# The first batch's scores and softmax in two halves of 128 tokens, and two batches' statistics ahead of the gates

## The chip, the cores and the metric

The kernel runs on one core of one Trainium2 chip. The metric is the device time in microseconds; the time before is 343.84 us, the median of 3 runs (343.61 to 345.21).

## The reference

One layer of a gated cross-attention block with a mixture-of-experts feed-forward, for 16 batches of 256 tokens with 128 features. All arrays are float32, and each batch has its own context of 1601 rows of 128 features.

```
q = layernorm(x) @ Wq.T + bq ;  k = ctx @ Wk.T ;  v = ctx @ Wv.T + bv
probs = softmax(q @ k.T / sqrt(128))                  # over 1601 context rows
x = x + tanh(g_xattn) * ((probs @ v) @ Wo.T + bo)
h = layernorm(x)
expert = argmax(h @ router_w.T)                       # top 1 of 8, score = sigmoid(max)
x = x + tanh(g_ffn) * (swiglu_expert(h * score) + swiglu_shared(h))
```

## The kernel before

The key projection is folded into the query (m_qk, c_qk) and the value and output projections into one matrix (w_vo, b_vo), so that each batch multiplies with its raw context twice: `scores` (L1135) gives for each of 12 full chunks of 128 context rows a 128x256 tile (context row by token) in PSUM, and `weigh` (L1167) multiplies the exponentials with the context rows. The 12 chunks fill the six banks of ps_s, two chunks to a bank; the thirteenth chunk of 65 rows is `scores_last` (L1147), which writes the left half of the bank ps_q. The right half of ps_q (ps_small) serves in turn the transposed x (`turn_x`, L1120), the query (`query`, L1131), the turned maxima (`turn_max`, L1157) and the spread maxima (`spread`, L1163). The bank ps_o takes the products of `weigh`, and at the start the products of the folded matrices (L1305 to L1308).

The softmax of a batch goes so. ScalarE copies bank 0 to `tops` (`keep_tops`, L575); VectorE takes the maximum with banks 1 to 4 (`more_tops`, L760), folds to 256 columns (`fold_tops`), takes in bank 5 and the last chunk (`last_tops`, L772); TensorE turns the result; VectorE reduces it to the negated maximum of each token (`negated_max`, L783); ScalarE puts it on a diagonal (`spread_diagonal`, L580), TensorE spreads it over the partitions, and ScalarE keeps it as `less_max` (L587). VectorE then adds it to all scores out of PSUM (`less_last`, `less`, L789 to L799), and ScalarE takes the exponentials in place (`exponential_last`, `exponential`, L567 to L573). A bank of ps_s can be overwritten by the next batch's scores when `less` has read it.

Each engine runs an order written out by hand, `step(b, ...)`, once for each batch (`over_batches`, L219: batches 0 to 4 alone, then a loop of 4 turns of two batches, then the rest). In step b, TensorE makes the scores of batch b, with the transposed x and the query of batch b + 1 between them, and then weighs batch b - 1. ScalarE in step b takes the exponentials of batch b - 1, with `keep_xn_t(b + 1)` (L544) behind the fourth of the full banks and `keep_query(b + 1)` (L547) behind the fifth. The semaphores count: `less_done` 7 to a batch, `scores_done` 7, `max_step` 8, `exp_done` 7.

Batch 0 has no batch before it: nothing can be weighed while its softmax is made, and there TensorE runs fillers (`idle`, L1113, products of a bf16 matrix of ones) at L1286, L1292 and L1299, 56 in all. At the start, VectorE computes `statistics(0)`, `statistics(1)`, the folded matrices, then waits for the gates (ScalarE's tanh of two numbers that come with row_in), forms w_vo, b_vo and ones_r (L916 to L922), and converts four small integer tables (L923 to L931). All loads of x and the context go through SyncE's queue in the order of L268 to L281.

Of the kernel before, what the change touches and what calls it, by code (L numbers as in the profile page):

```python
# [14 lines left out]
def flamingo_layer(nc, x, ctx_t, ctx_n, ctx_tail, weights, bias_row, expert_gu, expert_down, shared_gu, shared_down, out):  # L15
# [6 lines left out]
    BANK = 512  # L22
# [35 lines left out]
    with ctx:  # L58
# [3 lines left out]
        def pb(name, shape, dt=F32):  # L62
# [109 lines left out]
        ps_small = ps_q[:, T * 128:2 * T * 128]  # L172
        ps_place = ps_small[:, 0:T * E].rearrange("p (t e) -> p t e", e=E)
# [18 lines left out]
                 "xn2_lo_ready w_down_in w_gu_in w_hi_ready w_lo_ready x_hi_ready x_lo_ready xs_turned gu_done silu_ready hid_ready hid_turned hid_t_ready down_done y_kept out_ready pool_out_ready stored "  # L192
                 "gate_done up_done wide_silu wide_hid wide_down wide_added last_added").split()
# [43 lines left out]

        def splits(b):

            return type(b) is not int or b == 4  # L240
# [26 lines left out]
        def _(sp):  # L267
            sp.dma_start(X[:, 0:2, :, :], x[0:2].rearrange("b (p t) d -> p b t d", t=T)).then_inc(S["ld_x"], 16)  # L268
            sp.dma_start(w_in[:, :], weights).then_inc(S["ld_w"], 16)
            sp.dma_start(ctx_raw[0][:, 0:NK], ctx_t[0]).then_inc(ctx_t_in[0], 16)  # L270
# [6 lines left out]
            sp.dma_start(X[:, 2:4, :, :], x[2:4].rearrange("b (p t) d -> p b t d", t=T)).then_inc(S["ld_x_next"], 16)  # L277
# [100 lines left out]
        def _(pool):  # L378
# [29 lines left out]
            def reciprocal_std(b, par):  # L408
# [4 lines left out]
                wait(pool, "veps_ready", b + 1)  # L413
                pool.tensor_tensor(rstd[:, par, :], mv[:, par, :, 1], powers[:, 0, :], ALU.pow).then_inc(S["rstd_ready"], 1)
# [70 lines left out]
            def step(b, half, par, has):  # L485
                if has(-4):
                    scale_rows(b - 4, half - 2, par)
                if starting(b):
                    reciprocal_std(2, 0)
# [10 lines left out]
                if has(3):  # L500
                    reciprocal_std(b + 3, 1 - par)
# [5 lines left out]
            number_rows()  # L507
            pool.wait_ge(S["fold_ready"], 4)
# [32 lines left out]
        def _(act):  # L541
# [25 lines left out]
            def exponential_last(b, par):  # L567
                wait(act, "less_done", PARTS * b + 1)
                act.activation(probs_t[par][0:KR, KF, :, :], probs_t[par][0:KR, KF, :, :], ACT.Exp).then_inc(S["exp_done"], 1)

            def exponential(b, par, k):
                wait(act, "less_done", PARTS * b + k + 2)
# [49 lines left out]

            def step(b, half, par, has):
                if has(-1):
# [6 lines left out]
                if has(0):  # L631
                    keep_tops(b)
                if type(b) is int and b == 1:
                    normalize(2, 0)
# [20 lines left out]
                if has(2) and not starting(b):  # L655
# [87 lines left out]
        def _(dve):  # L743
# [122 lines left out]

            def step(b, half, par, has):
                if has(-1):
# [30 lines left out]
                if starting(b):  # L899
                    dve.wait_ge(S["ld_x_next"], 16)  # L900
                    statistics(2, 0)
                if type(b) is int and b == 1:
                    dve.wait_ge(S["ld_x_rest"], 16)
                if has(3):
                    statistics(b + 3, 1 - par)

# [8 lines left out]

            dve.wait_ge(S["gates_ready"], 1)  # L916
# [6 lines left out]
            dve.tensor_copy(rank_f[:, :, :], rank_i[:, :, :]).then_inc(S["rank_ready"], 1)  # L923
            dve.wait_ge(S["region_clear"], 1)
            dve.tensor_copy(region_top[0:1, :, :], region_i[0:1, :, :]).then_inc(S["rank_ready"], 1)
            dve.tensor_copy(slot_f[:, :, :], slot_i[:, :, :]).then_inc(S["rank_ready"], 1)
            dve.wait_ge(S["rank_ready"], 3)
            dve.tensor_tensor(up_to[:, :, :], rank_f[:, 0, :].rearrange("p (o f) -> p o f", o=1).to_broadcast([128, E, E]),
                              rank_f[:, 0, :].rearrange("p (e o) -> p e o", o=1).to_broadcast([128, E, E]),
                              ALU.is_ge).then_inc(S["rank_ready"], 1)  # L930
            dve.wait_ge(S["rank_ready"], 4)  # L931
# [178 lines left out]
        def _(pe):  # L1110
# [9 lines left out]
            def turn_x(b):  # L1120
# [3 lines left out]
                wait(pe, "less_done", PARTS * (b - 2) + 1)  # L1124
# [365 lines left out]
```

## Time and profile before

| | |
|---|---|
| median of 3 runs | 343.84 us (343.61 to 345.21) |
| the profiled execution's own time | 344.66 us |
| its span | 342.9 us |
| TensorE busy | 331.4 us, 97% |
| VectorE busy | 255.4 us, 74% |
| ScalarE busy | 198.2 us, 58% |
| GpSimd busy | 172.4 us, 50% |
| mean granted clock of TensorE | 0.998 |

The span is from the first to the last instruction; the profiled execution took 1.76 us more than its span. Busy time counts the fillers as well. A float32 product appears as two matmul records.

### The profile page before, as it was taken

The numbers are of one execution on the slowest core, as the hardware profiler recorded it, in microseconds if no ns is written. First come the engines' busy times: TensorE is split into PE (matmuls) and PEld (weight loads), VectorE is DVE, ScalarE is ACT, GpSimd is POOL, SyncE is SP. The second block draws the span as 40 slices with busy tenths as digits, with TensorE's granted clock in tenths as the row PEclk, the third lists the DMA queues.
The fourth block names the chain that finished last, engine by engine and source line by source line (L and its number), as shares of the span: only waits on it lengthen the run. The fifth ranks groups of instructions, "written<-read, shape, count | busy, mean of one in ns | idle before, by whom it ended". The sixth has DMA issues, their size and how long they took to land.

```text
span 342.9 us, 8815 instructions
## 1 busy us (share of the span) xinstructions
PE 331.4 (97%) x2328; PEld 296.5 (86%) x2329; DVE 255.4 (74%) x774; ACT 198.2 (58%) x512; POOL 172.4 (50%) x310
## 2 busy tenths in 40 slices
PE   7989999999999999999999999999998999999995
PEld 6779899898998999989989999888786888888884
DVE  2686877978889888888798877974685666676456
ACT  3355765866859658677586674666322554555420
POOL 6332042375665755756557435335740566666742
PEclk9999999999999999999999999999999999999999
DMA  6990624617347165172461642300541233322167
GB/s 210 300 302 8 193 54 139 203 53 239 109 132 230 42 203 164 74 237 79 158 209 41 196 125 85 106 8 17 154 79 46 79 88 86 88 81 77 55 230 268
DMA packets 45611, 44.97 MB, mean 131 GB/s; under 512 B 3088, under 2 KB 40096, under 8 KB 45584
## 3 DMA queue, kind: packets, MB, share of 16 engines
q1 hardware_dynamic: 42736, 39.70, 37.6%
q0 software_dynamic: 2272, 4.67, 4.2%
q10 hardware_dynamic: 576, 0.26, 0.4%
q8 instruction: 13, 0.21, 0.3%
q14 instruction: 14, 0.11, 0.1%
HBM read 36.87 MB, written 7.76 MB: 130 GB/s over the span
## 4 chain that ended last, share of the span: by engine, by line
PE 85%; DVE 5%; issue 3%; POOL 2%; DMA 2%; ACT 1%; DVEq 0%; SPq 0%; POOLq 0%; ACTq 0%
PE ps_o L1178 25%; PE ps_s L1142 23%; PE ps_s L1430 5%; PE ps_s L1400 3%; PE ps_s L1401 3%; PE ps_s L1402 3%; PE ps_s L1415 3%; PE ps_q L1133 2%; PE ps_o L1192 2%; PE ps_q L1222 2%; PE ps_q L1155 2%; DMA sorted_x<-xs,row_new 2%; PE ps_s L1246 2%; DVE probs_t_all L796 2%; PE ps_o L1186 1%
## 5 line engine op out<-in xcount | busy, mean ns | idle before, releaser
L1178 PE MATMUL ps_o<-ctx_rows_all,probs_t_all 128*128 128x129 f32 (+1 forms) x832 | 100.3, 274 | 0.0
L1178 PEld LDWEIGHTS ps_o<-ctx_rows_all,probs_t_all 128*128 128x128 f32 (+1 forms) x832 | 98.1, 191 | 1.7
L1142 PE MATMUL ps_s<-q_t,ctx_raw 128*128 128x256 f32 x384 | 95.2, 380 | 0.7 <-DVE probs_t_all L796 0.4
L1142 PEld LDWEIGHTS ps_s<-q_t,ctx_raw 128*128 128x128 f32 x384 | 68.3, 190 | 7.9 <-issue 1.0
L573 ACT ACTIVATE probs_t_all<-probs_t_all 128x512 f32<-128x512 f32 x96 | 59.2, 623 | 2.6 <-DVE probs_t_all L796 2.5
L796 DVE TENSOR_TENSOR probs_t_all<-ps_s,less_max 128x512 f32<-128x512 f32 x96 | 58.7, 677 | 0.0
L530 POOL DMA_INDIRECT token_y<-y_sorted,numbers x39 | 37.7, 967 | 34.6 <-DVE y_sorted L1078 18.2
L482 POOL DMA_INDIRECT sorted_x<-xs,row_new x32 | 32.8, 1025 | 40.5 <-DVE row_new L865 34.7
L766 DVE TENSOR_TENSOR tops<-ps_s,tops 128x512 f32<-128x512 f32 x64 | 43.9, 686 | 3.9 <-PE ps_s L1142 1.6
L584 ACT ACTIVATE spread_max<-ident,neg_max 128x128 fp32r<-128x128 f32 x32 | 11.1, 394 | 35.0 <-DVE neg_max L786 35.0
L728 ACT ACTIVATE ctx_raw<-ps_s 128x256 f32<-128x256 f32 x39 | 14.9, 383 | 28.3 <-PE ps_s L1402 28.3
L1072 DVE TENSOR_TENSOR ctx_raw<-ps_s,ctx_raw 128x256 f32<-128x256 f32 x39 | 16.5, 424 | 14.0 <-ACT ctx_raw L728 13.8
L1430 PE MATMUL ps_s<-ctx_rows_all,ctx_raw 128*128 x156 | 24.1, 277 | 0.0
L456 POOL TENSOR_TENSOR X<-X,b_vo 128x256 f32<-128x256 f32 (+1 forms) x16 | 11.7, 735 | 20.9 <-ACT xn L556 19.2
L1430 PEld LDWEIGHTS ps_s<-ctx_rows_all,ctx_raw 128*128 128x128 f32 x156 | 20.5, 191 | 0.3
L442 POOL TENSOR_TENSOR xn_lo<-xn_new,xn_hi 128x256 fp32r<-128x256 f32 (+1 forms) x16 | 12.0, 747 | 16.1 <-ACT xn_hi L609 14.7
L679 ACT ACTIVATE silu_wide<-ps_s 128x512 f32<-128x512 f32 x16 | 9.5, 598 | 18.3 <-PE ps_s L1230 15.8
L1400 PE MATMUL ps_s<-w_gu_hi,x_hi 128*128 x39 | 18.9, 484 | 0.6 <-DVE ctx_raw L1072 0.6
L778 DVE TENSOR_TENSOR tops_q<-ps_s,tops_q 128x256 f32<-128x256 f32 x32 | 13.6, 424 | 3.2 <-PE ps_s L1142 0.7
L1415 PEld LDWEIGHTS ps_s<-ident,ctx_raw 128*128 128x128 f32 x78 | 10.6, 140 | 6.1 <-issue 0.7
L1401 PE MATMUL ps_s<-w_gu_lo,x_hi 128*128 x39 | 15.4, 396 | 0.0
L556 ACT ACTIVATE xn<-X,shift,rstd 128x128 f32<-128x128 f32 (+1 forms) x32 | 13.9, 482 | 2.7 <-POOL shift L418 2.7
(170 smaller groups left out, 650.9 us busy)
## 6 DMA issues: line engine op xcount, KB each, us to landing
ctx_raw<-ctx_t SPq DMA_DIRECT2D x16, 800.5 KB, 6.0
ctx_rows_all<-ctx_n SPq DMA_DIRECT2D x16, 768.0 KB
x_sorted<-sorted_x SPq DMA_DIRECT2D x39, 64.5 KB
w_raw<-expert_gu SPq DMA_DIRECT2D x8, 256.0 KB, 4.4
probs_t_all<-token_y SPq DMA_DIRECT2D x4, 512.0 KB, 5.4
out<-X SPq DMA_DIRECT2D x7, 256.0 KB, 2.8
X<-x SPq DMA_DIRECT2D x1, 1536.0 KB, 10.5
token_y<-y_sorted,numbers POOLq DMA_INDIRECT x39, 2.2
```

What stands on the lines that cost most here:

```text
L482: pool.indirect_dma_start(sorted_x[:, :], bass.IndirectOffsetOnAxis(row_new[par][:, t:t + 1], 0), xs[par][:, t, :], None).then_inc(scatter ...
L530: pool.indirect_dma_start(token_y[:, :], bass.IndirectOffsetOnAxis(numbers[:, j:j + 1], 0), y_sorted[j % DEPTH][:, :], None).then_inc(y_ou ...
L573: act.activation(probs_t[par][:, 2 * k:2 * k + 2, :, :], probs_t[par][:, 2 * k:2 * k + 2, :, :], ACT.Exp).then_inc(S["exp_done"], 1)
L766: dve.tensor_tensor(tops[:, :], ps_s[:, k * BANK:(k + 1) * BANK], tops[:, :], ALU.max).then_inc(S["max_step"], 1)
L796: dve.tensor_tensor(probs_t[par][:, 2 * k:2 * k + 2, :, :].rearrange("p c t q -> p c (t q)"), ps_s[:, k * BANK:(k + 1) * BANK].rearrange(" ...
L1072: dve.tensor_tensor(hid[j][:, :], ps_gu[j][:, FF:2 * FF], silu[j][:, :], ALU.mult).then_inc(S["hid_ready"], 1)
L1142: last = pe.matmul(ps_s[:, c * T * 128:(c + 1) * T * 128], ctx_raw[par][:, c * 128:(c + 1) * 128], q_t[par][:, :], start=True, stop=True)
L1178: last = pe.matmul(ps_o[:, t * A:(t + 1) * A], probs_t[par][0:n, c, t, :], ctx_rows[par][0:n, c, :], start=(c == 0), stop=(c == KC - 1))
L1400: pe.matmul(ps_gu[j], x_hi[j][:, :], w_gu_hi[:, cols], start=True, stop=False)
L1401: pe.matmul(ps_gu[j], x_hi[j][:, :], w_gu_lo[:, cols], start=False, stop=False)
L1415: last = pe.transpose(ps_ht[1 - j][:, c * 128:(c + 1) * 128], hid[1 - j][:, c * 128:(c + 1) * 128], ident[:, :])
L1430: last = pe.matmul(ps_y[j][:, 0:D], hid_t[j][:, c, :], w_down[:, bass.ds((e * FC + c) * D, D)], start=(c == 0), stop=(c == FC - 1))
```

## The change

- Batch 0 alone gets its own `first_step` on TensorE, ScalarE and VectorE. Its scores are made in two halves of 128 tokens: the first half's 12 chunks fill banks 0 to 2 (four chunks of 128x128 to a bank, `quad`), the second half's banks 3 to 5. Each half has its own maximum, turning, diagonal, spreading and subtraction. The first half's last chunk, turned maximum and spread maximum lie in ps_o, the second half's in ps_q.
- VectorE subtracts in the order half 0 bank 0, [negated maximum of half 1], half 0 banks 1 and 2, half 1 banks 3 to 5, then the last chunk of both halves, which now counts on a semaphore of its own, `half_less`. `exponential_last(0)` waits for both of these.
- The fillers of batch 0 on TensorE are gone. The spreading of the second half's maximum is in step 1, behind the first two chunks of batch 1.
- ScalarE in step 1: `keep_tops(1)` and `normalize(2)` come ahead of the exponentials of batch 0.
- The load of x[2:4] is issued third instead of fifth, ahead of the first context. `statistics(2)` and `statistics(3)` are ahead of the gates on VectorE, `reciprocal_std(2)` and `(3)` ahead of `add_bias(0)` on GpSimd. The small tables (`number_experts`) are at the end of VectorE's step 1.
- `reciprocal_std` waits for `xn_ready` of two batches before.

```diff
+        last_half = [ps_o[0:KR, 0:128], ps_q[0:KR, 128:256]]
+        turned_half = [ps_o[:, 128:256], ps_small[:, 128:256]]
+        spread_half = [ps_o[:, 256:384], ps_small[:, 128:256]]
@@ sync @@
             sp.dma_start(w_in[:, :], weights).then_inc(S["ld_w"], 16)
+            sp.dma_start(X[:, 2:4, :, :], x[2:4].rearrange("b (p t) d -> p b t d", t=T)).then_inc(S["ld_x_next"], 16)
             sp.dma_start(ctx_raw[0][:, 0:NK], ctx_t[0]).then_inc(ctx_t_in[0], 16)
...
-            sp.dma_start(X[:, 2:4, :, :], x[2:4].rearrange("b (p t) d -> p b t d", t=T)).then_inc(S["ld_x_next"], 16)
@@ gpsimd: reciprocal_std, and its order @@
                 wait(pool, "veps_ready", b + 1)
+                wait(pool, "xn_ready", b - 1)
+                settle(pool)
...
             number_rows()
+            reciprocal_std(2, 0)
+            reciprocal_std(3, 1)
             pool.wait_ge(S["fold_ready"], 4)
@@ scalar @@
+            def first_step():
+                keep_tops_half(0)
+                keep_xn_t(1)
+                keep_tops_half(1)
+                keep_query(1, 1)
+                for t in range(T):
+                    spread_diagonal_half(t)
+                    keep_less_max_half(t)
             def step(b, half, par, has):
+                if starting(b):
+                    return first_step()
+                if second(b):
+                    keep_tops(1)
+                    normalize(2, 0)
                 if has(-1):
                     exponential_last(b - 1, 1 - par)
                     exponential(b - 1, 1 - par, 0)
@@ vector @@
+            def fold_half(t):
+                wait(dve, "half_step", 4 * t + 2)
+                if t == 1:
+                    wait(dve, "half_turned", 1)
+                dve.tensor_tensor(tops_q[:, :], tops[:, 0:T * 128], tops[:, T * 128:], ALU.max).then_inc(S["half_step"], 1)
+                wait(dve, "half_step", 4 * t + 3)
+                one = tops_q[:, t * 128:(t + 1) * 128]
+                dve.tensor_tensor(one, tops_q[:, 0:128], tops_q[:, 128:256], ALU.max).then_inc(S["half_step"], 1)
+                wait(dve, "half_step", 4 * t + 4)
+                wait(dve, "scores_done" if t else "half_scores", PARTS if t else 1)
+                dve.tensor_tensor(one[0:KR, :], last_half[t], one[0:KR, :], ALU.max).then_inc(S["max_step"], STEPS // T)
+            def less_half(t, k):
+                wait(dve, "less_max_ready" if t else "half_less_max", 1)
+                dve.tensor_tensor(probs_t[0][:, 4 * k:4 * k + 4, t, :], quad(t, k).rearrange("p (c q) -> p c q", c=4),
+                                  less_max[:, t * 128:(t + 1) * 128].rearrange("p (o q) -> p o q", o=1).to_broadcast([128, 4, 128]),
+                                  ALU.add).then_inc(S["less_done"], 2 if t == 0 and k == 0 else 1)
+            def first_step():
+                tops_half(0, 1)
+                tops_half(0, 2)
+                fold_half(0)
+                negated_max_half(0)
+                tops_half(1, 1)
+                tops_half(1, 2)
+                fold_half(1)
+                less_half(0, 0)
+                negated_max_half(1)
+                less_half(0, 1)
+                less_half(0, 2)
+                for k in range(3):
+                    less_half(1, k)
+                for t in range(T):
+                    less_last_half(t)
@@ tensor @@
+            def first_step():
+                scores_half(0, range(KF))
+                scores_last_half(0)
+                turn_x(1)
+                scores_half(1, range(0, 4))
+                query(1)
+                scores_half(1, range(4, 6))
+                turn_max_half(0)
+                scores_half(1, range(6, KF))
+                spread_max_half(0)
+                scores_last_half(1)
+                turn_max_half(1)
             def step(b, half, par, has):
+                if starting(b):
+                    return first_step()
...
                 if has(0):
-                    for c in range(4):
+                    for c in range(2):
+                        scores(b, half, par, c)
+                if second(b):
+                    spread_max_half(1)
+                if has(0):
+                    for c in range(2, 4):
                         scores(b, half, par, c)
...
-                if starting(b):
-                    idle(ps_o, 3 * FILL)
```

## Rows read from the trace of the kernel before

**Rows 1.** The page: busy time, share of the span, instructions of each engine.
```profile
PE 331.4 (97%) x2328; PEld 296.5 (86%) x2329; DVE 255.4 (74%) x774; ACT 198.2 (58%) x512; POOL 172.4 (50%) x310
```
**Rows 2.** Windows: stretch, busy time of the engines, clock, DMA share, GB/s.
```profile
8.00:9.00 1.00, 0.88 (x9) 0.59 (x7) 0.00 (x0) 0.24 (x1) 1.00 (x2) 1.00 0.93 363
40.00:50.00 10.00, 10.00 (x76) 9.34 (x75) 7.69 (x22) 5.86 (x15) 3.33 (x9) 1.00 0.19 67
```
**Rows 3.** TensorE in order of time: start, length, instruction [idle before <-releaser].
```profile
9.77 4.12 PE L1142 MATMUL ps_s<-q_t,ctx_raw 128*128 128x256 f32 x18 [0.27 <-ACT q_t L550]
...
14.59 0.70 PE L1133 MATMUL ps_q<-xn_t,m_qk 128*128 128x256 f32 x2
...
16.42 1.06 PE L1116 MATMUL ps_o<-ones 128*128 128x128 bf16 x16
17.65 0.44 PE L1160 MATMUL ps_q<-ident,tops_q 128*128 128x128 f32 x2 [0.17 <-DVE tops_q L781]
...
19.33 0.38 PE L1165 MATMUL ps_q<-spread_max,ones_r 128*128 128x256 f32 x1 [0.35 <-ACT spread_max L584]
...
21.48 4.12 PE L1142 MATMUL ps_s<-q_t,ctx_raw 128*128 128x256 f32 x18 [0.41 <-DVE probs_t_all L796]
...
26.30 0.70 PE L1133 MATMUL ps_q<-xn_t,m_qk 128*128 128x256 f32 x2
...
28.12 1.95 PE L1178 MATMUL ps_o<-ctx_rows_all,probs_t_all 128*128 128x129 f32 x16
```
**Rows 4.** VectorE in order of time, the same columns.
```profile
10.52 0.35 DVE L917 TENSOR_SCALAR w_vo<-ps_o,g_tanh 128x128 f32<-128x128 f32 x1 [3.27 <-ACT g_tanh L672]
10.79 0.28 DVE L918 TENSOR_TENSOR b_vo<-ps_o,row_in 128x128 f32<-128x128 f32 x1
...
11.79 0.64 DVE L928 TENSOR_TENSOR up_to<-rank_f 128x64 f32<-128x64 f32 x1
12.46 3.08 DVE L766 TENSOR_TENSOR tops<-ps_s,tops 128x512 f32<-128x512 f32 x4
15.57 0.42 DVE L770 TENSOR_TENSOR tops_q<-tops 128x256 f32<-128x256 f32 x1
...
20.35 0.39 DVE L792 TENSOR_TENSOR probs_t_all<-ps_q,less_max 65x256 f32<-65x256 f32 x1
20.66 3.67 DVE L796 TENSOR_TENSOR probs_t_all<-ps_s,less_max 128x512 f32<-128x512 f32 x6
...
31.33 0.25 DVE L757 BATCH_NORM_AGGREGATE mv<-stats 128x2 f32<-128x6 f32 x2 [0.18 <-DVE stats L751]
32.88 0.42 DVE L792 TENSOR_TENSOR probs_t_all<-ps_q,less_max 65x256 f32<-65x256 f32 x1 [1.30 <-ACT less_max L590]
```
**Rows 5.** ScalarE in order of time, the same columns.
```profile
10.29 0.19 ACT L672 ACTIVATE g_tanh<-row_in 128x2 f32<-128x2 f32 x1
...
18.58 0.69 ACT L584 ACTIVATE spread_max<-ident,neg_max 128x128 fp32r<-128x128 f32 x2 [2.79 <-DVE neg_max L786]
...
20.77 0.42 ACT L569 ACTIVATE probs_t_all<-probs_t_all 65x256 f32<-65x256 f32 x1 [0.64 <-DVE probs_t_all L792]
...
23.88 1.14 ACT L573 ACTIVATE probs_t_all<-probs_t_all 128x512 f32<-128x512 f32 x2
25.86 0.38 ACT L545 ACTIVATE xn_t<-ps_q 128x256 f32<-128x256 f32 x1 [0.84 <-PE ps_q L1128]
...
36.99 0.62 ACT L596 ACTIVATE o_n<-ps_o,den_inv 128x128 f32<-128x128 f32 x2 [1.06 <-DVE den_inv L804]
```
**Rows 6.** SyncE's first context load (L270): its issue, and its time to landing.
```profile
L270 SPq DMA_DIRECT2D ctx_raw<-ctx_t x1: 424/424/424, 1.8 to 1.8; - x1
...
DMA to landing us min/median/max: 7.1/7.1/7.1
```
**Rows 7.** TensorE's fillers of the first microseconds, in order of time.
```profile
2.19 2.74 PE L1116 MATMUL ps_s<-ones 128*128 128x128 bf16 x24 [2.19 <-POOL empty_i L390]
...
7.66 0.61 PE L1116 MATMUL ps_s<-ones 128*128 128x128 bf16 x8
```

More of the change, by code:

```diff
@@ L236, in starting, with second, quad @@
             return type(b) is int and b == 0
+        def second(b):
+            return type(b) is int and b == 1
+        def quad(half, k):
+            n = 3 * half + k
+            return ps_s[:, n * BANK:(n + 1) * BANK]
         def splits(b):
@@ L499, in step @@
                     reciprocal_std2(b - 2, par)
-                if has(3):
+                if has(3) and not starting(b):
                     reciprocal_std(b + 3, 1 - par)
@@ L630, in step @@
                     exponential(b - 1, 1 - par, 1)
-                if has(0):
+                if has(0) and not second(b):
                     keep_tops(b)
-                if type(b) is int and b == 1:
-                    normalize(2, 0)
                 if has(-3):
@@ L654, in step @@
                     exponential(b - 1, 1 - par, 5)
-                if has(2) and not starting(b):
+                if has(2):
                     normalize(b + 2, par)
@@ L867, in step @@
             def step(b, half, par, has):
-                if has(-1):
+                if starting(b):
+                    return first_step()
+                if has(-1) and not second(b):
                     less_last(b - 1, 1 - par)
@@ L905, in step @@
                     statistics(b + 3, 1 - par)
+                if second(b):
+                    number_experts()
             dve.wait_ge(S["ld_x"], 16)
@@ L1124, in turn_x @@
                 wait(pe, "less_done", PARTS * (b - 2) + 1)
+                if type(b) is int and b == 2:
+                    wait(pe, "half_less", T)
                 wait(pe, "route_step", 3 * (b - 4) + 1)
@@ L1149, in scores_last @@
                 wait(pe, "less_done", PARTS * (b - 1) + 1)
+                if second(b):
+                    wait(pe, "half_less", T)
                 if has(1):
@@ L1248, in down, with scores_half @@
                 last.then_inc(S["wide_down"], 1)
+            def scores_half(t, blocks):
+                wait(pe, ctx_t_in[0], 16)
+                wait(pe, "q_ready", 1)
+                for c in blocks:
+                    last = pe.matmul(quad(t, c // 4)[:, c % 4 * 128:(c % 4 + 1) * 128], ctx_raw[0][:, c * 128:(c + 1) * 128],
+                                     q_t[0][:, t * 128:(t + 1) * 128], start=True, stop=True)
+                    if c % 4 == 3:
+                        last.then_inc(S["scores_done"], 1)
@@ L1290, in step @@
                     turn_max(b)
-                if starting(b):
-                    idle(ps_o, 2 * FILL)
                 if has(-1):
```

81 lines of the change are left out of this document (60 added, 21 removed).

## The prediction

> **What bounds the kernel now.** I read the page first, then the busy time by stretches, then each engine in order of time from 0 to 42 us, and last the landing of the early loads. TensorE is busy for 97% of the span [rows 1], and in a stretch of the steady part for 10.00 us of 10 [rows 2]: whatever moves TensorE's work there moves the end by as much. What the change can win is therefore one thing: the time between the scores of batch 0 and those of batch 1. Batch 0's scores begin at 9.77 us, the first of batch 1 at 21.48 us, released by VectorE's subtraction out of bank 0 [rows 3]. Nothing but fillers, one turning and one spreading lies between 16.42 and 21.48. From 21.48 on TensorE goes almost without a hole: its next marks are the query of batch 2 at 26.30 and the weighing of batch 0 at 28.12 [rows 3]. I measure the change by when these marks come: everything behind them (the subtraction of batch 1, the third batch, the loop, the experts) hangs on TensorE's place in its order and moves with them.
>
> **The change part by part.** I lay the new order out with the durations of before.
>
> *TensorE, batch 0.* A product of 129 columns in float32 comes every 0.223 us (16 records, eight products, in 1.95 us less the last one's drain of 0.16) [rows 3], so 0.222 for 128 columns. From 9.77 us: 0.07 of start, 24 half chunks (5.33), the first half's last chunk (0.22), x turned (0.22), the query (0.54, its 0.70 without drain), the first maximum turned (0.13, under half of the 0.44 of two [rows 3]), and 0.16 of drain: the second half's bank 5 is ready at 16.45. The full-width order reaches the same point with 12 chunks of 0.44 (nine in 4.12 less the drain); halves cost TensorE nothing to speak of.
>
> *VectorE, first half.* The gates end near 11.5 now, the four tables (0.99 us) follow to 12.43, where the 0.64 from 11.79 ends, and the first maximum starts at 12.46 [rows 4]. The tables leave this place, so the first half's two maxima can run from 11.8 to 13.5, as bank 1 (11.77) and bank 2 (12.66) come. Fold, second fold, last chunk: done at about 14.65, just as TensorE gets to turn it (14.75). No wait on the path. Statistics of batches 2 and 3 (1.95 us, four pairs like the one at 31.33 [rows 4]) stand ahead of the gates: VectorE is idle for 3.27 us there, up to 10.52 [rows 4], released by the tanh of 10.29 [rows 5]; they fit, if x[2:4] has landed, and it is third in the queue.
>
> *VectorE, second half.* This is the path. Maximum of bank 5 16.48 to 17.17 (0.69; four are 3.08 [rows 4]); fold 0.03 + 0.42 to 17.62; second fold of 128 columns 0.04 + 0.28 to 17.94 (0.28 is the 128x128 operation at 10.79); last chunk 0.10 + 0.28 to 18.32. Then the subtraction of bank 0 runs 18.24 to 18.92 and frees it: TensorE starts batch 1 at 19.06 (the 0.14 of before between subtraction and product kept), 2.42 us earlier than 21.48. Negated maximum to 19.12, diagonal 0.04 + 0.39 to 19.56 (two take 0.69 [rows 5]). TensorE is in batch 1's first two chunks until 19.99, spreads then, done at 20.30; ScalarE keeps it 0.03 + 0.31 (the 128x128 copies at 36.99 [rows 5]) to 20.64. Three subtractions of the second half at a pitch of 0.60 (six in 3.67 [rows 4]) from 20.68 to 22.48, two last chunks of 65x128 at 0.18 and 0.27: `half_less` is full at 22.93.
>
> *ScalarE, step 1.* Here the gain is given back. The first exponential waits for `half_less`, thus for the end of all subtractions, where before it waited for the first one (20.77 [rows 5]). And `keep_xn_t(2)` stands behind the last chunk's exponential and four full ones. So: 22.96, +0.37, four exponentials at a pitch of 0.52 (two in 1.14 [rows 5]) = 2.08 to 25.41, keep_xn_t 0.38 to 25.79, and the query of batch 2 at 25.85. TensorE has done chunks 0 to 9 of batch 1 by about 23.8 (19.06 + 0.93 + 0.06 + 7 x 0.43 + 0.22 + 0.43) and waits some 2.0 us in front of this query. Before, keep_xn_t itself had waited 0.84 us for the turned x [rows 5]. Of the 2.42 us that bank 0 is freed earlier, 26.30 - 25.85 = 0.45 are left.
>
> *Behind it.* Two chunks, the last chunk and the query's copy keep their old distances (the fifth exponential is from 25.69 to 26.31 and keep_query follows it). The weighing of batch 0 starts then at 28.12 - 0.45, its exponentials being done. VectorE's maxima of batch 1 start at 22.9 instead of 24.24 and wait for bank 5 as before. The tables (0.99 us, ending with the 0.64 at 11.79) now stand behind statistics that ended at 31.58, before the subtraction at 32.88 that was idle for 1.30 us [rows 4]: hidden, with 0.3 us over; without that cover they would cost up to 1.0 us. normalize(2) and keep_tops(1) go from 20.64 to 22.0 on ScalarE, ahead of 22.96: nothing. GpSimd's reciprocals come while it waited for the gates; biases for batches 0 and 1 end near 15 and are needed at 39. Its new wait for `xn_ready` is for a batch whose normalization add_bias has already waited for in the same step, and what queues behind it is not late.
>
> *The loads.* x[2:4] (0.26 MB) now goes ahead of the first context. That context was issued at 1.8 and took 7.1 us [rows 6], so it landed at 8.9; the first product starts at 9.77, released by ScalarE. Cover: 0.8 us with 0.1 for the semaphore. 0.26 MB at the 363 GB/s of that moment [rows 2] are 0.72 us; at the context's own rate (0.82 MB in 7.1 us, 115 GB/s) 2.3 us. A load can't come earlier from this, so the cost is 0 to 1.5 us on the start; I take 0.2, near the first, because most of the bytes moved before 8.9 belonged to later loads. row_in lands later too (0.5 to 0.7), which puts the tanh at 10.8 and the gates' end at 12.0 against 11.8 needed: within the first half's margin. The second context load waits for the last score of batch 0, at 16.6 then and now.
>
> *The clock.* Fillers: 24 took 2.74 us at the start, a pitch of 0.11, and later eight took 0.61, a pitch of 0.06 [rows 7]: the same product at the lower level (1.2 GHz) and at the higher one (2.4 GHz), reached after some 4 us of dense products. The change takes the fillers away and leaves TensorE idle from 16.6 to 18.4 and, behind batch 1's tenth chunk, from 23.9 to 25.9. Idle stretches that long appear nowhere in the trace of before once the higher level is reached. If the level fell at the first, 4 us of products at twice the time would end two us late and be swallowed by the wait before the query; at the second they would be lost. The Trainium skill, TensorE: Matmul & The Clock Gate, section "The HAM clock gate", says that the default is the throttled state and that an idle window brings it back; it speaks against dropping fillers, and by it the change could lose those two us. [...]
>
> **The sum.** Half-chunk path -0.45, later context +0.2: -0.25 us. The profiled execution's own 344.66 gives 344.4. The median of the runs shown is 0.82 lower, so 343.84 - 0.25 = 343.6. Bounds: the half's subtractions read and write in runs of 128 elements, which no row shows; between no more than the 0.60 of the contiguous ones and the 0.77 of a dependent maximum, at most three times 0.17 = +0.5. About twelve hand-overs at 0.03 to 0.14 each are known to 0.05: 0.6 either way, by which the negative end is -1.0.
>
> **The rivals.**
> 1. *The whole 2.4 us stay* (341.4). For it: TensorE starts batch 1 that much earlier. Against: ScalarE works in order, and no step between 22.96 and 25.85 can be left out. It would need the query not to wait.
> 2. *The first context lands late*, by the higher price: 2.3 - 0.8 = 1.5 on the start, -0.45 + 1.5 = +1.05 net: 344.9. It decides as soon as x[2:4] costs the context more than 0.8 + 0.45 = 1.25 us. For it: context 0's 7.1 us show that it shares the engines badly. Slower than before, by less than can be told.
> 3. *The clock falls in the wait before the query.* Then about 4 us of the weighing run at half speed: -0.25 + 2.2 = +1.9 us, 345.8. It decides from the first product after 25.9 whose pitch is 0.43 instead of 0.22.
> 4. *The tables or the hand-overs eat the rest*: no gain, 343.8 to 344.3.
>
> **How the numbers follow.** The forecast 0.55, rival 4 0.2, rival 2 0.12, rival 3 0.07, rival 1 0.03, and 0.03 for something else that makes it faster. 0.5% is 1.7 us, about what a measurement here can tell. Forecast and rivals 2 and 4 all lie within it; rival 1 gives faster, with the something else 0.05; rival 3 mostly slower, 0.06. Range: from the forecast with all bounds its way (343.84 - 1.3 = 342.5) to rival 2 and the spread of the runs above it, 345.0.
>
> **What would show it.** In the trace of after: batch 1's first product near 19.1; `exponential_last` released by the second 65x128 subtraction near 23; an idle time of some 2 us before the product L1133 of batch 2, released by keep_xn_t; no idle on VectorE lost to the tables; the first score still at 9.8 to 10.0; matmul pitches of 0.22 in the weighing of batch 0. Wrong would be: no wait before that query (rival 1), or a first score past 10.5 (rival 2).

## The result, and the profile after

The changed kernel is slower by about half a per cent: 345.44 us median (343.88 to 348.67, 19 executions) against 343.96 us (343.18 to 345.5, 19) of before beside it, ratio 1.0046 [1.0024, 1.0067]. Forecast were 343.6 us and a range up to 345.0. The profiled execution took 346.56 us, 1.90 more than that of before, with a mean granted clock of 0.992 against 0.998.

TensorE of the changed kernel in order of time, the marks of [rows 3] with what lies between them:
```profile
12.19 2.92 PE L1360 MATMUL ps_s<-q_t,ctx_raw 128*128 128x128 f32 x24 [0.19 <-ACT q_t L565]
...
18.66 0.38 PE L1370 MATMUL ps_q<-q_t,ctx_raw 128*65 128x128 f32 x2
20.71 0.33 PE L1375 MATMUL ps_q<-ident,tops_q 128*128 128x128 f32 x1 [1.67 <-DVE tops_q L940]
21.40 1.70 PE L1246 MATMUL ps_s<-q_t,ctx_raw 128*128 128x256 f32 x4 [0.36 <-DVE probs_t_all L948]
22.54 0.67 PE L1380 MATMUL ps_q<-spread_max,ones_r 128*128 128x128 f32 x1
23.00 4.31 PE L1246 MATMUL ps_s<-q_t,ctx_raw 128*128 128x256 f32 x14
...
28.68 0.70 PE L1237 MATMUL ps_q<-xn_t,m_qk 128*128 128x256 f32 x2 [0.71 <-ACT xn_t L560]
...
30.51 1.95 PE L1284 MATMUL ps_o<-ctx_rows_all,probs_t_all 128*128 128x129 f32 x16
```
Read against [rows 3]: the first score comes 2.42 us later (12.19 for 9.77), batch 1's first product 9.21 us behind it (11.71 before), the query of batch 2 16.49 behind it (16.53 before), the weighing 18.32 (18.35 before). The halves did free the first bank earlier, by 2.50 us. In this trace a wait before the query took most of that back, and the clock took the rest (0.65 us, worked out below). The same kernel by stretches (columns as in [rows 2]):
```profile
21.00:22.00 1.00, 0.64 (x3) 0.56 (x3) 1.00 (x4) 0.40 (x1) 0.00 (x0) 0.88 1.10 320
22.00:23.00 1.00, 1.00 (x4) 0.77 (x3) 0.64 (x2) 0.00 (x0) 0.00 (x0) 0.50 1.22 312
...
25.00:26.00 1.00, 1.00 (x6) 0.86 (x5) 1.00 (x4) 0.14 (x1) 0.67 (x1) 0.92 0.37 154
```
The granted clock is at its lower level (0.50, 1.2 GHz) for 3.4 us from 21.8; before it fell, TensorE had been idle for 1.67 us. The trace of before has no such stretch until TensorE's last product.

The late start is in the first load, w_in: 4.7 us to its landing, 2.9 before. What it delayed is the folding, which begins at 6.33 instead of 4.81; with it the rise of the clock came later (at 11.5 instead of 7.3), and eight fillers ahead of the first score took 1.06 us where the second line of [rows 7] has 0.61. Of the 2.4 us, 0.8 are gone again by the first sorted rows (their turning is at 261.36, before at 259.75): the scatter in front of them took 4.57 us instead of 5.67.

### The profile page after: what moved, and what is told of

It is laid out like the page before. It is cut to its first block, busy times and chain, and to the rows that moved or that the text cites. A ratio compares the mean times of both kernels' runs of the same rounds, so it can differ in the third digit from the quotient of the medians.

```text
span 344.8 us, 8788 instructions
## 1 busy us (share of the span) xinstructions
PE 330.7 (96%) x2299; PEld 296.8 (86%) x2300; DVE 256.0 (74%) x778; ACT 198.4 (58%) x514; POOL 172.5 (50%) x310
## 4 chain that ended last, share of the span: by engine, by line
PE 83%; DVE 5%; issue 4%; DMA 3%; ACT 2%; POOL 2%; SPq 0%; DVEq 0%; POOLq 0%; ACTq 0%
PE ps_o L1284 25%; PE ps_s L1246 21%; PE ps_s L1574 5%; PE ps_s L1544 3%; PE ps_s L1546 3%; PE ps_s L1545 3%; PE ps_s L1559 2%; PE ps_q L1237 2%; PE ps_o L1298 2%; PE ps_q L1328 2%; PE ps_q L1261 2%; PE ps_s L1360 2%; PE ps_s L1352 2%; DMA w_in<-weights 1%; DVE probs_t_all L840 1%
## 5 line engine op out<-in xcount | busy, mean ns | idle before, releaser
L1246 PE MATMUL ps_s<-q_t,ctx_raw 128*128 128x256 f32 x360 | 91.3, 385 | 0.4 <-DVE probs_t_all L948 0.4
L1246 PEld LDWEIGHTS ps_s<-q_t,ctx_raw 128*128 128x128 f32 x360 | 64.9, 193 | 7.3 <-issue 0.5
L840 DVE TENSOR_TENSOR probs_t_all<-ps_s,less_max 128x512 f32<-128x512 f32 x90 | 55.1, 677 | 0.0
L810 DVE TENSOR_TENSOR tops<-ps_s,tops 128x512 f32<-128x512 f32 x60 | 41.2, 686 | 2.7 <-PE ps_s L1246 0.2
L772 ACT ACTIVATE ctx_raw<-ps_s 128x256 f32<-128x256 f32 x39 | 14.9, 383 | 28.4 <-PE ps_s L1546 27.1
L602 ACT ACTIVATE spread_max<-ident,neg_max 128x128 fp32r<-128x128 f32 x30 | 10.4, 394 | 32.2 <-DVE neg_max L830 32.2
L1546 PE MATMUL ps_s<-w_gu_hi,x_lo 128*128 x39 | 15.4, 395 | 0.0
L775 ACT ACTIVATE ctx_raw<-ps_s 128x256 f32<-128x256 f32 x39 | 14.8, 379 | 1.1 <-PE ps_s L1559 1.1
```

Source lines behind the costliest of these rows:

```text
L810: dve.tensor_tensor(tops[:, :], ps_s[:, k * BANK:(k + 1) * BANK], tops[:, :], ALU.max).then_inc(S["max_step"], 1)
L840: dve.tensor_tensor(probs_t[par][:, 2 * k:2 * k + 2, :, :].rearrange("p c t q -> p c (t q)"), ps_s[:, k * BANK:(k + 1) * BANK].rearrange(" ...
L1246: last = pe.matmul(ps_s[:, c * T * 128:(c + 1) * T * 128], ctx_raw[par][:, c * 128:(c + 1) * 128], q_t[par][:, :], start=True, stop=True)
L1546: pe.matmul(ps_gu[j], x_lo[j][:, :], w_gu_hi[:, cols], start=False, stop=True).then_inc(S["gu_done"], 1)
```

## The experiments

Seventeen runs follow, five of them of a kernel that had run already, each beside the kernel before on the same chip. The first gap is TensorE's idle time in front of the turning of the second half's maximum; the second gap is its wait before the query of batch 2. "Fillers back" means 20 products of the bf16 ones in the changed kernel's first gap. Behind each median stand the ratio to the kernel before and, in brackets, its 95% interval; a ratio isn't always quite that of the medians. Absolute times differ a little between chips (before took 343.96 to 344.85 us), so the ratios are to be compared.

**Which part costs: the load, the statistics, the halves, the fillers.**

e1_load_third is the kernel before with `x[2:4]` loaded third. 

> The kernel before with one change: the load of x[2:4] is issued third (ahead of the first context) instead of fifth. Theory L (that load shares the DMA engines with w_in and delays it): w_in lands 4.7 us after its issue instead of 2.9, the folded products start near 6.3 us instead of 4.8, the first fillers fall apart and the clock's rise is later, the first score is near 12.2 instead of 9.8, time + 1.5 to 2.4 us on before. Rival R (the late w_in of the changed kernel's trace was chance, and its loss lies in the halves): w_in lands at 2.9, first score 9.8, time within 0.3 us of before.

Measured: 344.01 against 344.15, 0.9998 [0.9988, 1.0008]; w_in lands after 2.9 us, the first score is at 9.73. The moved load alone costs nothing.

e2_load_fifth is the changed kernel with that load back in fifth place, the statistics left ahead of the gates. 

> The changed kernel with the load of x[2:4] back in fifth place; statistics(2) and (3) still stand ahead of the gates and now wait for it. Theory L: w_in lands at 2.9 again and the first score comes at 9.8, but x[2:4] lands at 10.6, so the gates end near 13.6, TensorE waits about 1 us before the first half's last chunk and 0.7 us before turning its maximum; query of batch 2 near 28.0, no better than the changed kernel's 28.7 by much: time 344.5 to 345.5. Rival R: same time as the changed kernel, 345.4, with the first score wherever w_in happens to land.

Measured: 346.32, 1.0068 [1.0047, 1.0089]. VectorE sits idle for 4.13 us, until 11.36, for x[2:4]; the statistics and then the gates come behind it, and the query stands 18.49 us behind the first score. Both theories had 345.5 or less. The early load is the price of the early statistics, not a gain of its own.

e3_halves_alone has the load fifth, `statistics(2)` and `(3)` behind the gates and the subtractions, and no fillers. 

> The changed kernel with the load of x[2:4] back in fifth place, statistics(2) behind ones_r on VectorE (in the place the tables had) and statistics(3) behind the last subtraction of batch 0: the halves without the early load. Theory L: first score 9.8, the first half's maximum is turned some 0.3 us late, the clock still falls in the first gap (0.4 us), query of batch 2 at 26.3 to 26.7 against 26.3 before: time 343.8 to 344.4, the same as before. Rival R (halves cost): the query is later than 27.5 though the first score is at 9.8, and the time is above 345.

Measured: 344.97, 1.0018 [1.0003, 1.0033]; 3.41 us of low clock from 19.3. The query is where Theory L had it (26.59), the time between the two theories.

e4_fillers is the changed kernel with the fillers back:
```diff
                 spread_max_half(0)
+                wait(pe, "q_ready", 2)
+                idle(ps_q[:, 256:384], 20)
                 scores_last_half(1)
```


> The changed kernel with 20 fillers on TensorE in its first gap, between the spreading of the first half's maximum and the second half's last chunk (they write a free part of ps_q). Theory C (the clock's fall at 21.9 cost 0.4 us, since the spreading of the second half stood behind two products at half speed): granted clock 1.00 from 20 to 30 us, the spreading 0.4 us earlier, the query of batch 2 0.4 us earlier behind the first score, time 0.4 us less than the changed kernel's. Rival (the low clock was swallowed by the wait before the query, as the prediction said): clock high, query and time unchanged within 0.1 us.

Measured: 343.69, 0.9991 [0.9982, 1.0001]. The loss of the change is gone: 1.9 us by the ratios, where my theory had 0.4. Its TensorE:
```profile
17.41 1.29 PE L1218 MATMUL ps_q<-ones 128*128 128x128 bf16 x20
...
20.14 1.10 PE L1246 MATMUL ps_s<-q_t,ctx_raw 128*128 128x256 f32 x4 [0.36 <-DVE probs_t_all L948]
20.89 0.41 PE L1380 MATMUL ps_q<-spread_max,ones_r 128*128 128x128 f32 x1
21.13 3.24 PE L1246 MATMUL ps_s<-q_t,ctx_raw 128*128 128x256 f32 x14
...
26.77 0.70 PE L1237 MATMUL ps_q<-xn_t,m_qk 128*128 128x256 f32 x2 [1.74 <-ACT xn_t L560]
```
Fourteen score records take 3.24 us here and 4.31 in the changed kernel; the idle time before the second turning is 0.53 instead of 1.67. The second gap, 1.74 us before the query, is still empty, and no low clock follows it.

**Is it the clock, and which gap?** e5_changed_again is the changed kernel unaltered. 

> The changed kernel unaltered, on the same chip as the next three and with a second trace of it. Theory C (TensorE's clock falls in the gap at 19 to 21 us, or in the wait before the query, in most executions): time 345 to 346, spread 2 us or more, executions whose mean clock is 1.0 near 344.2; w_in lands at about 3 us and the first score is near 9.8 to 10.2, so the late w_in of the first trace was chance. Theory L' (x[2:4] third delays w_in in this kernel often): first score after 11.5 again and the spread comes from it.

Measured: 346.54, 1.0060 [1.0038, 1.0081]. Its own trace has no low clock around batch 1, and there the halves can be read clean:
```profile
9.74 2.92 PE L1360 MATMUL ps_s<-q_t,ctx_raw 128*128 128x128 f32 x24 [0.27 <-ACT q_t L565]
...
19.33 1.10 PE L1246 MATMUL ps_s<-q_t,ctx_raw 128*128 128x256 f32 x4 [0.36 <-DVE probs_t_all L948]
20.08 0.41 PE L1380 MATMUL ps_q<-spread_max,ones_r 128*128 128x128 f32 x1
20.33 3.24 PE L1246 MATMUL ps_s<-q_t,ctx_raw 128*128 128x256 f32 x14
...
25.96 0.70 PE L1237 MATMUL ps_q<-xn_t,m_qk 128*128 128x256 f32 x2 [1.75 <-ACT xn_t L560]
```
The query is 16.22 us behind the first score (forecast 16.08), behind a wait of 1.75 (forecast 2.0). This execution lost its time at the other end of the kernel, see the last section.

e6_fill_wait has 24 fillers in the second gap alone:
```diff
                     scores(b, half, par, 9)
+                if second(b):
+                    idle(ps_o, 3 * FILL)
                 if has(1):
                     query(b + 1)
```


> The changed kernel with 24 fillers only in the second gap, the wait before the query of batch 2 (they write ps_o), none in the first. If the clock falls mainly in the first gap: time and spread as the changed kernel's, 345 to 346. If the second gap is where it costs (a fall there slows the weighing): 343.7 to 344.2, as with fillers in the first gap alone; low clock, if at all, only from 19 to 25 us.

Measured: 344.95, 1.0003 [0.9986, 1.0021]. Its twelve executions fall in two groups: six with a mean clock of 0.999 or more took 343.77 to 344.62, six with 0.995 or less 345.28 to 346.84. Fillers there don't keep the level: its trace has 3.41 us of low clock from 20.4, six microseconds before these fillers run, at 26.80. The groups' medians are 344.37 and 345.84, 1.5 us apart; the first lies 0.4 us below before (344.73), as e4 does (0.3), the second 1.1 us above. The median of all hides both. One thing doesn't fit "only the first gap matters": e6 is well below e5, the changed kernel on the same chip (1.0060 [1.0038, 1.0081]), though half of its executions fell. Fewer of them fell than in e5 (six of twelve, against seven of eight at 0.996 or less), which may be chance; whether fillers in the second gap help by themselves is not shown.

e9_changed_third (the changed kernel once more) and e10_changed_fourth (again) are one execution each. 

> The changed kernel unaltered, one more trace. What the traces so far show of it: w_in landed late and the clock fell at 21.9 in the first (query of batch 2 at 28.7), neither in the second (query at 26.0), where the end was late instead (the first return load took 5.2 us, VectorE's two adds 3.10 us). If the clock's fall is the common cause: granted clock 0.5 for some 3.3 us between 18 and 30 us, query 0.4 to 0.8 us later than 16.2 us behind the first score. If it is rather chance in the loads: clock high, w_in or the first return load late.

> As the run before, another execution: query of batch 2 at 16.2 us behind the first score with the clock high, 16.5 to 17.0 with it fallen once in the first gap; time above 345.5 only with a fall, a late w_in (over 3.5 us) or a late first return load (over 5 us).

Measured: 346.25 and 346.08, both with 3.41 us of low clock. In e9 it begins at 20.6, behind the spreading (20.18):
```profile
20.43 4.92 PE L1246 MATMUL ps_s<-q_t,ctx_raw 128*128 128x256 f32 x14
...
26.06 0.70 PE L1237 MATMUL ps_q<-xn_t,m_qk 128*128 128x256 f32 x2
```
The query stands 16.21 behind the first score, as in e5, and the slow scores (4.92 us instead of 3.24) were swallowed by the wait, as I had forecast. In e10 it begins a microsecond earlier:
```profile
19.94 2.05 PE L1246 MATMUL ps_s<-q_t,ctx_raw 128*128 128x256 f32 x4 [0.36 <-DVE probs_t_all L948]
21.43 0.67 PE L1380 MATMUL ps_q<-spread_max,ones_r 128*128 128x128 f32 x1
21.89 3.85 PE L1246 MATMUL ps_s<-q_t,ctx_raw 128*128 128x256 f32 x14
...
27.57 0.70 PE L1237 MATMUL ps_q<-xn_t,m_qk 128*128 128x256 f32 x2 [1.17 <-ACT xn_t L560]
```
Two score products now stand between the gap and `spread_max_half(1)`, and they take 1.49 us to the spreading instead of e5's 0.75. VectorE's second subtractions hang on it, in e10 and then in e5:
```profile
22.44 1.89 DVE L948 TENSOR_TENSOR probs_t_all<-ps_s,less_max 128x512 f32<-128x512 f32 x3 [1.25 <-ACT less_max L653]
```
```profile
20.84 1.89 DVE L948 TENSOR_TENSOR probs_t_all<-ps_s,less_max 128x512 f32<-128x512 f32 x3 [0.26 <-ACT less_max L653]
```
One more microsecond of idle time, and behind it `half_less`, all exponentials, keep_xn_t and the query. The distance to the query is 17.73 (expected were 17.0 at most), 1.51 more than in e5: 1.0 from the clock, 0.5 from the folds (below).

e11_before_again (344.73, no low clock at batch 1) and e12_fillers_again (345.44, none either) are one execution each too, on the same chip, where before took 344.85. 

> The kernel before unaltered, another trace. If w_in's and the return load's lateness are chance and not of the change: they show here as often (w_in 2.9 to 4.7, return load 3.6 to 5.4). If they come with the change: w_in 2.9, first score 9.8, return load 3.6 to 3.8, VectorE's two adds 1.6 to 1.9 us, time 343.6 to 344.7.

> The changed kernel with 20 fillers in the first gap, another trace: clock high from 18 to 30 us, query of batch 2 16.5 us behind the first score, as in its first trace, time 343.3 to 344.4 if w_in lands by 3.1 us; more by 1 us and up if it is late.

e11 is close to the second case of its expectation (first score at 9.76, w_in after 3.0 us). e12's w_in landed after 3.0 us and its clock stayed high, but it took 1 us more than the expectation allowed; some of that is behind the attention, see "What stays open".

**Presence or busy time.** e13_placebo has the same 20 fillers behind TensorE's last product. 

> The changed kernel with the same 20 fillers, but at the very end of TensorE's program, where nothing waits for them. Theory C (fillers work by keeping TensorE busy in the gap): time and spread as the changed kernel's, 1.5 to 2 us over before, low clock in the first gap in most executions. Rival P (they work by the length or place of the program): time as with fillers in the gap, within 0.3 us of before or below it, no late return load.

Measured: 345.64, 1.0030 [1.0012, 1.0048], low clock for 3.41 us from 19.5. The loss stays though the fillers are in the program: it is not their presence that counts, it is that they run in the gap.

e14_before_no_fillers is the kernel before with its three `idle` calls of batch 0 taken out and nothing else. 

> The kernel before without the 56 fillers of batch 0: TensorE is then idle from 16.6 to 21.5 us but for a turning at 17.7 and a spreading at 19.3. Theory C: the clock falls in this gap in nearly all executions, batch 1's 4.1 us of scores from 21.5 run partly at half speed with no wait behind them that swallows it, and the time is 1 to 1.7 us over before. Rival P (a fall costs little): within 0.4 us of before.

Measured: 346.78, 1.0050 [1.0033, 1.0067]. Its scores of batch 1 and its clock:
```profile
21.62 7.09 PE L1142 MATMUL ps_s<-q_t,ctx_raw 128*128 128x256 f32 x18 [1.77 <-DVE probs_t_all L796]
```
```profile
20.00:21.00 1.00, 0.00 (x0) 0.00 (x0) 0.82 (x5) 0.36 (x2) 0.90 (x2) 0.90 0.94 263
21.00:24.00 3.00, 2.38 (x6) 1.97 (x7) 3.00 (x6) 1.85 (x4) 1.51 (x5) 0.50 1.16 291
24.00:27.00 3.00, 3.00 (x9) 2.37 (x8) 1.15 (x2) 2.10 (x5) 0.73 (x1) 0.50 0.65 215
```
The 4.12 us of [rows 3] have become 7.09, and the query of batch 2 follows batch 1's first product by 7.78 us where it did by 4.82: in this trace the fall, 6.8 us of low clock from 20.8, costs 3.0 us there.
```profile
29.40 0.70 PE L1133 MATMUL ps_q<-xn_t,m_qk 128*128 128x256 f32 x2
```
Leaving out 56 products that compute nothing costs 2.0 us by the medians and 1.7 us by the ratio, as much as the whole change does, without one instruction of the halves.

e15_halves_filled is e3 with the fillers back. 

> The halves alone (x[2:4] fifth, statistics(2) behind ones_r, statistics(3) behind the subtractions) with 20 fillers in the first gap. Theory C: clock high, query of batch 2 at 26.0 to 26.5, time within 0.5 us of before, spread 1.3 us or less, and no late return load. Rival R (the halves cost): over 344.9 where before is near 344.2, spread 2 us and more as without fillers.

Measured: 344.45, 0.9991 [0.9979, 1.0002], the ratio of e4. So with fillers the early load and the early statistics add nothing to the halves. Without fillers they may cost something: e3, without them, is at 1.0018, the changed kernel at 1.0046 and 1.0060. Why is not shown.

Over all runs: of 78 executions of kernels without fillers in the first gap, 49 had a mean clock of 0.996 or less; of 68 with them, and of 89 of before beside them, none. The count is not exact for the fall at batch 1: TensorE's clock is low behind its last product as well, and the profiled execution of e5 stands at 0.996 with no fall at batch 1.

**Can the wait before the query go?** Both have the fillers back. e7_xt_early moves ScalarE's `keep_xn_t(2)` behind the first full exponential and `keep_query(2)` behind the second. 

> Fillers in the first gap, and on ScalarE in step 1 keep_xn_t(2) behind the first full exponential instead of the fourth, keep_query(2) behind the second instead of the fifth. Theory Q (the halves' gain is given back at the query, which waits for keep_xn_t behind four exponentials): the 1.74 us idle before the query shrinks to 0.2 to 0.5, the query comes 1.3 to 1.6 us earlier than with fillers alone, time 342.1 to 342.5. Rival (something behind it takes its place: VectorE's maxima of batch 1 or the exponentials under the weighing): a new idle of over 1 us between the weighing's start and 40 us, time above 343.2.

Measured: 343.01, 0.9948 [0.9933, 0.9964], 1.8 us below before by the ratio. The query is 15.31 us behind the first score, after a wait of 0.19.

e8_exp_order orders step 1 of ScalarE by what is ready:
```diff
+                    for k in range(3):
+                        exponential(0, 0, k)
+                    keep_xn_t(2)
+                    exponential(0, 0, 3)
+                    keep_query(2, 0)
+                    exponential(0, 0, 4)
+                    exponential(0, 0, 5)
+                    exponential_last(0, 0)
```
and the weighing of batch 0 waits for each pair of chunks by itself. 

> Fillers in the first gap, and in step 1 ScalarE takes the exponentials of the full banks as soon as the second half's subtractions allow it, the last chunk's exponential last, with keep_xn_t(2) behind the third and keep_query(2) behind the fourth; the weighing of batch 0 counts accordingly. Theory Q: TensorE doesn't wait at the query at all (idle under 0.2 us), the query is 1.8 to 2.0 us earlier than before's 26.3 when the first score is at 9.8, time 341.9 to 342.3, up to 0.4 us of it lost where TensorE turns batch 1's maximum. Rival: as in the run before, above 343.2.

Measured: 343.22, 0.9951 [0.9935, 0.9967]:
```profile
24.29 0.70 PE L1249 MATMUL ps_q<-xn_t,m_qk 128*128 128x256 f32 x2
...
26.12 1.95 PE L1299 MATMUL ps_o<-ctx_rows_all,probs_t_all 128*128 128x129 f32 x16
```
The wait is gone and the query is 2.01 us earlier than in [rows 3]; the time is 1.7 us below before by the ratio. The exponentials now start at 21.98, and no longer wait for the subtractions of the last chunk. e7 and e8 can't be told apart; both beat both kernels. Both took more than the 341.9 to 342.5 us expected, on a chip where before took 344.73 and not 343.96 or 344.15; the queries came within 0.1 us of where they were expected.

**The folds.** With fillers the query stood 16.5 to 16.8 behind the first score, not 16.2. VectorE and GpSimd in e4:
```profile
13.89 0.77 DVE L934 TENSOR_TENSOR tops_q<-tops 128x256 f32<-128x256 f32 x1
14.70 0.70 DVE L937 TENSOR_TENSOR tops_q<-tops_q 128x128 f32<-128x128 f32 x1
```
```profile
13.65 1.60 POOL L471 TENSOR_TENSOR X<-X,b_vo 128x256 f32<-128x256 f32 x2
```
The folds fall together with GpSimd's two biases, and take 0.77 and 0.70 us where [rows 4] has 0.42 for the wider one. e16_fill_bias holds the biases back:
```diff
             pool.wait_ge(S["fold_ready"], 4)
+            wait(pool, "max_step", STEPS)
             add_bias(0)
```


> The kernel of e4_fillers (changed kernel with 20 fillers in TensorE's first gap), and GpSimd's add_bias of batches 0 and 1 wait until the last maximum step of batch 0 is done, so that no GpSimd addition runs while VectorE folds the first half's maximum. Theory (VectorE's operations with two inputs in SBUF and GpSimd's additions slow each other): the folds on L934 and L937 take 0.42 and 0.29 us again (0.77 to 0.92 and 0.70 in e4), the idle time of TensorE before it turns the first half's maximum is at most 0.15 us (0.5 to 0.8 in e4), the query of batch 2 stands 16.1 to 16.3 us behind the first score (16.56 and 16.83 in e4 and e12), and the time is 0.2 to 0.5 us below that of e4, about 343.3 us against 343.69. Rival (the folds are slow for another reason, say because they stand right behind the last maximum step): folds, distance and time as in e4. A second rival: the biases now end so late that batch 0's expert tops or the first values wait for them, and what the folds gain is lost there: folds short, time as in e4 or up to 1 us longer.

Measured: 344.25 against 344.63, 0.9988 [0.9973, 1.0002]:
```profile
13.85 0.42 DVE L935 TENSOR_TENSOR tops_q<-tops 128x256 f32<-128x256 f32 x1
14.31 0.29 DVE L938 TENSOR_TENSOR tops_q<-tops_q 128x128 f32<-128x128 f32 x1
```
```profile
18.80 1.41 POOL L471 TENSOR_TENSOR X<-X,b_vo 128x256 f32<-128x256 f32 x2 [5.22 <-DVE tops_q L941]
```
Both folds are short, and the query is 15.85 behind the first score, 0.71 less than in e4. The collision is shown. The time is not measurably below e4's ratio of 0.9991. e17_exp_bias does the same to e8. 

> The kernel of e8_exp_order (fillers, and step 1 of ScalarE in another order) with the same held biases of batches 0 and 1. Theory (collision): the folds short again, the query of batch 2 0.3 to 0.5 us earlier than in e8 (14.0 to 14.2 us behind the first score against 14.51), and a time of 342.7 to 343.2 us, 0.994 to 0.995 of before, since some of it is given back at the turned maximum of batch 2. Rival: no change of the folds, time as e8 (0.9951).

Measured: 343.07 against 344.63, 0.9953 [0.9938, 0.9968], query at 14.14 (14.51 in e8), time as e8. The 0.4 to 0.7 us at the query are still there at the last full chunk's product of the scores, in the last batch: it stands 209.95 us behind the first score in e16 and 210.66 in e4, 208.55 in e17 and 208.92 in e8. They are lost, or hidden, in the part behind, whose length differs by more than that from trace to trace (see "What stays open").

## Why the prediction was wrong

*The halves: right but for the folds.* Batch 1 begins 9.21 us behind the first score where the folds ran freely (the changed kernel's own trace, e16; forecast 9.29), and 9.58 to 10.19 where they didn't (e5, e9, e4, e10, e12). The prediction let GpSimd's biases "end near 15" and gave their meeting with the folds no price; it is 0.4 to 1.0 us. The gain is given back before the query in a wait of 1.75 (forecast 2.0); in e5 0.31 of it are left at the query, measured from the first score (forecast 0.45). With the fillers back the kernel stands at 0.9991, some 0.3 us below before. That this is near my -0.25 proves nothing: the interval reaches 1.0001, and e4's query stands no earlier behind the first score (16.56) than before's (16.53). Rival 1 is answered too: the whole gain needed the query not to wait, and e7 and e8 had to reorder ScalarE for it. Two slips in the sum decided nothing: its lower bound is -1.0, but the range took -1.3; and rival 3 priced at 2.2 us what the clock paragraph calls two.

*The loads: near enough.* Forecast 0.2; e1 shows no cost (0.9998). The first trace, with its start 2.42 us late, looked like my rival 2, but what was late there was w_in, issued ahead of the moved load, and in the other twelve traces of kernels with that load third it landed after 2.9 to 3.8 us. Not all of this is settled: the first score is past 11 us in three of these thirteen traces (the changed kernel's own, e6, e17) and in none of the six others.

*The clock: the step that failed.* The sum has no term for taking the fillers away. The prediction said of the first gap that a fall there "would end two us late and be swallowed by the wait before the query", and gave 0.07 to a fall only at the second gap. What the runs show in place of that nothing is 1.9 us (e4 against the changed kernel) and, on the kernel before, 1.7 us by the ratio (e14). The fall comes at the first gap (seven traces, none at the second), and it is swallowed only in part. From bank 0's release to the query it is 6.63 us in e5, e4 and e9 and 6.64 in e16, and 7.28 in the changed kernel's own trace and 7.63 in e10: the fall cost 0 in e9, 0.65 and 1.0 us in these two. One thing was misread there. The spreading of the second half's maximum had been moved behind two products of batch 1, so these are ahead of the chain that sets the query, not beside it; I had priced them at the high clock. The sign was there: [rows 3] shows fillers all through before's gap, and no idle time above 0.41 us.

The Trainium skill, TensorE: Matmul & The Clock Gate, section "The HAM clock gate", says that the throttled state is the default and that an idle window brings it back, which spoke against the removal. The traces agree in that the lower level came behind idle time of TensorE. An idle time of 1.66 or 1.67 us at the first gap was followed by it in six of eight traces (not in e2 and e5), and the 1.77 us of e14, with 1.16 and 1.24 us idle shortly before, in its one trace. The 1.74 or 1.75 us before the query, with dense products in front, were followed by it in none of six (e2, e4, e5, e12, e15, e16).

*What stays open.* That the missing fillers are the loss is shown, on both kernels; the way from them to the time is shown only in part. They are worth 1.9 to 2.4 us by the ratios (0.9991 against 1.0046 and 1.0060); at the query the traces of the changed kernel show 0 to 1.0 us of it. Its four traces have the query on average 16.66 us behind the first score, and the three with fillers in the same order (e4, e12, e15) 16.62, since in these the folds were slower. Among the 27 executions of the changed kernel the five at a mean clock of 0.999 or more have a median of 344.37 and the 17 at 0.996 or less one of 346.17, but five at 0.997 and 0.998 have 345.99. Part of the loss thus goes with something else than the fall at batch 1. It isn't in the attention behind the query: from the query of batch 2 to the last full chunk's product of the scores all 19 traces take 194.0 to 194.4 us, so up to there everything does move with the query, as predicted. Behind that product, in the experts and the end, they take 121.8 to 124.3 us: 122.6 in before, and 122.0, 124.1, 124.3 and 122.6 in the four of the changed kernel. A part of that is at the end of the kernel, below. Why a given execution falls and another doesn't is open as well.

## What to carry to other kernels

Fillers are a part of the kernel's clock, not padding: before you take them out of an idle stretch, run the kernel without them and with nothing else changed, and ask which product behind the gap heads a chain. A gain on one engine is worth what the next in-order engine lets through: here halving the softmax freed the first bank 1.5 to 2.5 us earlier and gave 0.3 us at best, not clear of nothing, and another order of ScalarE's step 1 gave some 1.4 more (0.9951 against 0.9991). Take several traces and each execution's mean clock before explaining half a per cent: the first trace here pointed at a late load that most others don't have, and one median (e6) stood between two groups.

## What the runs showed of the hardware

VectorE's additions and maxima with both operands in SBUF and GpSimd's additions slow each other. Beside GpSimd's biases the maximum of 128 columns takes 0.70 us instead of 0.29, that of 256 columns 0.77 (e4) or 0.92 (e10) instead of 0.42, and the two biases take 1.60 us instead of 1.41. The changed kernel's own trace is the control: there GpSimd's biases (14.21 to 15.62) fell beside VectorE's maxima out of PSUM, which kept their 0.69. The Trainium skill, SBUF — State Buffer, section "Who interferes with whom", says that a VectorE instruction with two SBUF inputs contends with GpSimd instructions that read SBUF, and that one with at most one SBUF input, outside the 2-port modes, doesn't; the traces agree, with 0.70 for 0.29 us and 0.69 unchanged.

The same happens at the end, and it is where e5 lost its time:
```profile
335.49 3.10 DVE L1189 TENSOR_TENSOR X<-X,probs_t_all 128x512 f32<-128x512 f32 x2
```
```profile
332.62 5.43 POOL L552 TENSOR_TENSOR X<-X,probs_t_all 128x512 f32<-128x512 f32 x4 [6.70 <-DMA probs_t_all<-token_y]
```
The same in the trace of before:
```profile
335.88 1.72 DVE L1087 TENSOR_TENSOR X<-X,probs_t_all 128x512 f32<-128x512 f32 x2
```
```profile
331.44 5.01 POOL L537 TENSOR_TENSOR X<-X,probs_t_all 128x512 f32<-128x512 f32 x4 [5.14 <-DMA probs_t_all<-token_y]
```
In e5 the two additions of VectorE begin 0.39 earlier and end 1.0 later, because the rows that GpSimd adds landed after 5.2 us instead of 3.7 and its additions reach further into VectorE's. Three of nine traces without fillers in the first gap have this (e3, e5, e9: 3.0 to 3.3 us), none of ten with them; whether that is more than chance I can't say.
